# Routing tokens to experts in one go, or batch by batch

## The diff under test

The statistics, the normed rows and the router's weights get room that lives through both blocks. The statistics are closed in two turns: tiles 0 to 11 in the attention's slot 64, on VectorE, with the root on ScalarE in slot 67, and tiles 12 to 15 at the start of the experts. The first twelve tiles are also normed in slot 64. The two router loads move from the head of SP's queue in the experts to its head in the attention. TensorE turns batch b + 1 ahead of batch b's logits, into banks 0 and 1 or 2 and 3 in turn; the logits of each batch have a bank of their own (4 to 7). VectorE makes the choices batch by batch, and computes the slots of batch 0 first, then the owners, then the other batches' slots; GpSimd waits for each batch's slots before its 16 scatters. Unit 1 of the shared expert goes behind the small products.

```diff
# finish_statistics, take_root: all tiles -> a slice of tiles
+EARLY, LATE = slice(0, TILES - TB), slice(TILES - TB, TILES)
# first_attention, SP:
+            sp.dma_start(k.wr[:, :, :], chunked(i["L0_ffn_router_w"])).then_inc(k.router_loaded, 16)
+            sp.dma_start(k.wrb[:, :], everyone(i["L0_ffn_router_bias"])).then_inc(k.router_loaded, 16)
# VectorE:
-            finish_statistics(ve, k, stat)
+                if s == END:
+                    finish_statistics(ve, k, stat, EARLY)
+                    for t in range(TILES - TB):
+                        ve.tensor_scalar(k.rows[:, t, :], k.x[:, t, :], k.mean[:, t:t + 1], k.rstd[:, t:t + 1],
+                                         ALU.subtract, ALU.mult)
# ScalarE:
-            take_root(act, stat)
+                if s == END + LAG:
+                    take_root(act, stat, EARLY)
# experts, GpSimd:
-            pool.wait_ge(placed, 1)
-            pool.wait_ge(normed, TILES)
+            pool.wait_ge(normed, TB)
             pool.wait_ge(k.slots_wiped, 16 * WIPES)
             for t in range(TILES):
+                if t % TB == 0:
+                    pool.wait_ge(placed, t // TB + 1)
# VectorE: route's first half becomes choose(b), on 4 tiles each; its last part give_places(b)
+        def choose(ve, b):
+            tiles = slice(b * TB, (b + 1) * TB)
+            ve.wait_ge(logits, b + 1)
+            ve.tensor_copy(logit[:, tiles, :].rearrange("p t e -> p (t e)"),
+                           bank[:, LOGITS[b], 0:TB * EXPERTS]).then_inc(step, n.up())
...
+            for t in range(b * TB, (b + 1) * TB):
+                ve.wait_ge(step, n.now())
+                ve.tensor_tensor(seen[:, t + 1, :], seen[:, t, :], chosen[:, t, :], ALU.add).then_inc(step, n.up())
+            ve.tensor_reduce(negpeak[:, tiles], logit[:, tiles, :], AX.X, ALU.max, negate=True).then_inc(wide_made, 1)
+        def give_places(ve, b):
...
+            ve.tensor_scalar(slot[:, tiles, :], top[:, tiles, 0:TOPK], -1.0, None, ALU.add).then_inc(placed, 1)
+            for b in range(B):
+                choose(ve, b)
...
+            give_places(ve, 0)
             ve.wait_ge(counted, 3)
             ve.tensor_scalar(owner[:, :], owner_at[0:1, :], -1.0, None, ALU.add).then_inc(owners_kept, 1)
...
+            for b in range(1, B):
+                give_places(ve, b)
-            for t in range(TILES):
+            finish_statistics(ve, k, k.stat1, LATE, 1)
+            for t in range(TILES - TB, TILES):
                 ve.tensor_scalar(rows[:, t, :], k.x[:, t, :], k.mean[:, t:t + 1], k.rstd[:, t:t + 1],
# ScalarE:
+            take_root(act, k.stat1, LATE, 1)
...
-            act.wait_ge(wide_made, 1)
+            act.wait_ge(wide_made, B)
# TensorE:
+        def turn_batch(pe, b):
+            if b == B - 1:
+                pe.wait_ge(normed, TB)
+            if b >= 2:
+                pe.wait_ge(xt_ready, (b - 1) * C)
+            for c in range(C):
+                for j in range(TB):
+                    mm = transpose_features(pe, k, bank[:, 2 * (b % 2) + c, :], rows[:, b * TB:b * TB + TB, :], j, c)
+                mm.then_inc(turned, 1)
+            turn_batch(pe, 0)
             for b in range(B):
+                if b + 1 < B:
+                    turn_batch(pe, b + 1)
+                logits_of(pe, b)
             pe.wait_ge(shared_in, 16 * 3 * SHARED_TILES)
             shared_in_part(pe, 0)
-            shared_in_part(pe, 1)
...
+            shared_in_part(pe, 1)
             shared_out_part(pe, 0)
```

More of the change, by code:

```diff
@@ L87, with finish_statistics @@
 ROOT_AT, STAT_STEPS = 7, 12
-def finish_statistics(ve, k, s, turn=0):
+def finish_statistics(ve, k, s, tiles=slice(0, TILES), turn=0):
     step = s.step
-    ve.wait_ge(s.tile_done, (turn + 1) * TILES)
+    ve.wait_ge(s.tile_done, tiles.stop)
     n = Tally(turn, STAT_STEPS)
[L95 to L100, removed]
+    mean, rstd = k.mean[:, tiles], k.rstd[:, tiles]
+    half, spread, var, std, r0, r1 = (v[:, tiles] for v in (s.half, s.spread, s.var, s.std, s.r0, s.r1))
+    ve.tensor_tensor(mean, s.stats[:, tiles, 1], s.stats[:, tiles, 4], ALU.add).then_inc(step, n.up())
+    ve.tensor_tensor(half, s.stats[:, tiles, 1], s.stats[:, tiles, 4], ALU.subtract).then_inc(step, n.up())
+    ve.tensor_tensor(spread, s.stats[:, tiles, 2], s.stats[:, tiles, 5], ALU.add).then_inc(step, n.up())
@@ L101, in finish_statistics @@
     ve.wait_ge(step, n.now())
-    ve.tensor_scalar(k.mean[:, :], k.mean[:, :], 0.5, None, ALU.mult).then_inc(step, n.up())
-    ve.scalar_tensor_tensor(out=s.half[:, :], in0=s.half[:, :], scalar=0.25, in1=s.half[:, :],
+    ve.tensor_scalar(mean, mean, 0.5, None, ALU.mult).then_inc(step, n.up())
+    ve.scalar_tensor_tensor(out=half, in0=half, scalar=0.25, in1=half,
                             op0=ALU.mult, op1=ALU.mult).then_inc(step, n.up())
-    ve.tensor_scalar(s.spread[:, :], s.spread[:, :], 1.0 / D, EPS, ALU.mult, ALU.add).then_inc(step, n.up())
+    ve.tensor_scalar(spread, spread, 1.0 / D, EPS, ALU.mult, ALU.add).then_inc(step, n.up())
@@ L120, in finish_statistics, with take_root @@
     assert n.n == STAT_STEPS
     ve.wait_ge(step, n.now())
-def take_root(act, s, turn=0):
+def take_root(act, s, tiles=slice(0, TILES), turn=0):
     act.wait_ge(s.step, turn * STAT_STEPS + ROOT_AT)
-    act.activation(s.std[:, :], s.var[:, :], ACT.Sqrt).then_inc(s.root, 1)
+    act.activation(s.std[:, tiles], s.var[:, tiles], ACT.Sqrt).then_inc(s.root, 1)
+EARLY, LATE = slice(0, TILES - TB), slice(TILES - TB, TILES)
 def load_and_constants(k):
@@ L655, in route @@
             ve.wait_ge(step, n.now())
[L656 to L658 removed]
+            ve.tensor_tensor(ranked[:, tiles, 0:EXPERTS], logit[:, tiles, :],
+                             bias[:, :].unsqueeze(1).broadcast_to(mine), ALU.add).then_inc(step, n.up())
@@ L672, in route @@
+            for t in range(b * TB, (b + 1) * TB):
                 ve.wait_ge(step, n.now())
                 ve.tensor_tensor(seen[:, t + 1, :], seen[:, t, :], chosen[:, t, :], ALU.add).then_inc(step, n.up())
+            ve.tensor_reduce(negpeak[:, tiles], logit[:, tiles, :], AX.X, ALU.max, negate=True).then_inc(wide_made, 1)
+        def give_places(ve, b):
+            tiles = slice(b * TB, (b + 1) * TB)
+            mine = [P, TB, EXPERTS]
+            ve.tensor_tensor(place[:, tiles, :], seen[:, tiles, :], base[:, :].unsqueeze(1).broadcast_to(mine),
+                             ALU.add).then_inc(step, n.up())
+            ve.wait_ge(step, n.now())
+            ve.tensor_tensor(place[:, tiles, :], place[:, tiles, :], chosen[:, tiles, :], ALU.mult).then_inc(step, n.up())
+            ve.wait_ge(step, n.now())
+            for t in range(b * TB, (b + 1) * TB):
+                ve.max(top[:, t, :], place[:, t, :]).then_inc(step, n.up())
+            ve.wait_ge(step, n.now())
+            ve.tensor_scalar(slot[:, tiles, :], top[:, tiles, 0:TOPK], -1.0, None, ALU.add).then_inc(placed, 1)
@@ L829, in shared_out_part, with logits_of @@
             mm.then_inc(down_done, 1)
+        def turn_batch(pe, b):
[7 more added lines that the diff above has]
+                mm.then_inc(turned, 1)
+        def logits_of(pe, b):
+            if b == 0:
+                pe.wait_ge(k.router_loaded, 32)
+            pe.wait_ge(xt_ready, (b + 1) * C)
+            for t in range(b * TB, (b + 1) * TB):
+                for c in range(C):
+                    mm = pe.matmul(bank[:, LOGITS[b], (t % TB) * EXPERTS:(t % TB + 1) * EXPERTS],
+                                   xt[:, c, t * P:(t + 1) * P], wr[:, c, :], start=c == 0, stop=c == C - 1)
+            mm.then_inc(logits, 1)
         def turn_pair(pe, m):
```

83 lines of the change are left out of this document (32 added, 51 removed).

## What the kernel has to compute

```python
x = x + _L0_attn_ref(_layernorm(x), ...)       # 4 heads of 64, softmax over 512 keys
x = x + _L0_ffn_ref(_layernorm(x), ...)
# in _L0_ffn_ref, flat = 2048 tokens x 256:
logits = flat @ router_w                       # 64 experts
_, topk_idx = lax.top_k(logits + router_bias, 4)
topk_scores = softmax(logits) at topk_idx, made to sum to 1
routed = sum over the 4 experts of score * (silu(x wg) * (x wu)) wd      # expert width 64
shared = the same without scores, two shared experts of width 256
return routed + shared
```

## Baseline

| | us |
|---|---|
| median of 3 runs | 1820.45 (1818.64 to 1823.02) |
| profiled execution | 1826.01 |
| its span, first to last instruction | 1824.3 |
| TensorE busy | 1661.1 (91%) |
| VectorE busy | 1394.5 (76%) |
| ScalarE busy | 1240.1 (68%) |
| GpSimd busy | 1136.2 (62%) |

### Its profile

The page is one execution under the profiler, slowest core; times in us unless marked ns, Lnnn a source line. Parts: engine busy times, 40 slices in busy tenths (PEclk is TensorE's granted clock), DMA queues, the critical chain, the costliest instruction groups (busy, mean ns, idle before and its releaser), DMA issues.

```text
span 1824.3 us, 35219 instructions
## 1 busy us (share of the span) xinstructions
PE 1661.1 (91%) x13197; PEld 696.9 (38%) x13197; DVE 1394.5 (76%) x2990; ACT 1240.1 (68%) x1745; POOL 1136.2 (62%) x1077
## 2 busy tenths in 40 slices
PE   5998769899759999999998999999999899999984
PEld 3444545577523333333333333233233233233342
DVE  5666364244369777998998989999999899899835
ACT  3656211233249779998997889889889799898232
POOL 0000047467486375777777777777777777777770
PEclk9999689899869999999999999999999999999766
DMA  7500136899523021111111111111111111111120
GB/s 269 198 1 1 37 111 200 256 358 385 190 81 91 27 61 35 46 46 49 48 47 48 44 49 47 49 47 48 48 48 45 50 48 47 48 47 46 50 75 27
DMA packets 100520, 157.36 MB, mean 86 GB/s; under 512 B 23424, under 2 KB 69120, under 8 KB 100352
## 3 DMA queue, kind: packets, MB, share of 16 engines
q0 software_dynamic: 39488, 92.87, 17.3%
q1 hardware_dynamic: 43456, 45.47, 7.6%
q10 hardware_dynamic: 17408, 16.78, 2.7%
HBM read 109.94 MB, written 45.09 MB: 85 GB/s over the span
## 4 chain that ended last, share of the span: by engine, by line
PE 35%; POOL 27%; DVE 15%; issue 9%; ACT 2%; DMA 1%; DVEq 0%; POOLq 0%; ACTq 0%
POOL sgot L1119 23%; PE spre L1631 16%; DVE sunit L1231 6%; PE ssims L1641 4%; PE ebank L853 4%; POOL slot_rows L618 3%; PE ebank L840 2%; PE ebank L867 2%; DVE sprod L1266 2%; PE spre L1729 1%; DVE wqkraw L1241 1%; DVE wqkraw L1243 1%; DMA sgot<-kv_rows,wqkraw 1%; PE ebank L887 1%; POOL sgot L1097 1%
## 5 line engine op out<-in xcount | busy, mean ns | idle before, releaser
L1119 POOL DMA_INDIRECT sgot<-kv_rows,wqkraw x816 | 902.8, 1106 | 291.5 <-issue 245.0
L1631 PE MATMUL spre<-sunit,w2t 128*32 128x512 f32 x8192 | 941.3, 598 | 38.8 <-DVE sunit L1231 35.4
L1500 ACT ACTIVATE sunit<-spre,b 128x1024 f32<-128x1024 f32 x512 | 570.6, 1114 | 143.0 <-PE spre L1631 142.6
L1231 DVE TENSOR_SCALAR sunit<-hneg,hplus 128x512 f32<-128x512 f32 x1344 | 574.3, 487 | 17.6 <-PE spre L1631 11.2
L1631 PEld LDWEIGHTS spre<-sunit,w2t 128*32 128x32 f32 x8192 | 291.5, 111 | 640.2 <-issue 510.8
L1494 ACT ACTIVATE sunit<-hneg,hplus 128x512 f32<-128x512 f32 x704 | 482.3, 713 | 0.0
L1641 PE MATMUL ssims<-sunit,bands 128*32 128x512 f32 x2048 | 271.4, 596 | 0.4 <-ACT sunit L1500 0.4
L1641 PEld LDWEIGHTS ssims<-sunit,bands 128*32 128x32 f32 x2048 | 72.7, 111 | 147.3 <-issue 145.1
L594 POOL MEMSET ebefore<- 128x128 f32 x1 | 0.2, 204 | 194.8 <-POOLq L219 194.8
L793 ACT ACTIVATE epxt<-ebank 128x512 f32<-128x512 f32 x64 | 38.2, 597 | 110.2 <-DVE eyout L771 93.0
L618 POOL DMA_INDIRECT slot_rows<-erows,slot x64 | 64.1, 1002 | 67.2 <-DVE slot L697 48.0
(11 more groups left out here) (267 smaller groups left out, 1717.3 us busy)
## 6 DMA issues: line engine op xcount, KB each, us to landing
slot_rows<-blank SPq DMA_DIRECT2D x4, 4096.0 KB, 27.4
ewgu<-gate_up SPq DMA_DIRECT2D x128, 128.0 KB, 5.0
exin<-slot_rows POOLq DMA_DIRECT2D x64, 256.0 KB, 6.0
slot_out<-eyout ACTq DMA_DIRECT2D x64, 256.0 KB, 6.9
sgot<-kv_rows,wqkraw POOLq DMA_INDIRECT x816, 2.6
ewd<-L_ffn_wd SPq DMA_DIRECT2D x40, 64.0 KB, 2.5
x<-L_attn_x SPq DMA_DIRECT2D x4, 512.0 KB, 5.5
out<-sunit SPq DMA_DIRECT2D x3, 512.0 KB, 3.0
```

The costliest lines, as they stand in the source:

```text
L1119: pool.indirect_dma_start(out=got[:, n % 2, key, :], out_offset=None, in_=k.kv_rows[n // TB][:, :], in_offset=bass.IndirectOffsetOnAxis(ap ...
L1231: ve.tensor_scalar(out, a, c, 0.0, ALU.add, ALU.max).then_inc(on_vector, 1)
L1500: act.activation(unit2[:, t % 2, 2 * h:2 * h + 2, :], pre[:, h, :, :], ACT.Relu, bias=b2[:, 0:1]).then_inc(hidden, 1)
L1631: mm = pe.matmul(pre[32 * g:32 * g + 32, h, c % 2, :], k.w2t[:, 32 * (g % 2):32 * (g % 2) + 32], unit1[:, t % R, 2 * c + g // 2, :], start ...
```

## Expected

The prediction took one serial line from the attention's end through router, choices and 64 scatters as the bound. First scatter 21.0 us earlier less 0.6 for scatters gave 20.4, so 1820.45 became 1800.0 us, range 1794 to 1807.

## Measured

Change in run time: -1.2%.

The changed kernel takes 1798.42 us in the median (1792.87 to 1803.59, 6 runs), the kernel before 1819.93 beside it (1818.09 to 1823.02): ratio 0.9875, 95% interval 0.9852 to 0.9899, or 18 to 27 us less. The forecast was 1800.0, with a range of 1794 to 1807.

What follows compares the result with a forecast made beforehand.

Steps and rivals of the forecast that it cites:

- logits before 210: Sign at TensorE's router batches that would show the forecast wrong; it had the logits ending near 215 at clock 0.50.
- main case: TensorE's clock stays at 0.50 through the four batches, logits end at 215.3, time 1800.0; chance 0.68.
- the clock rival: TensorE's clock rises among the batches, VectorE binds, counts at 217.2, 3.1 us earlier, time 1797; chance 0.17.
- Norming in the attention's end: Closing and norming twelve tiles fits VectorE's 9.46 us idle time; next block starts 2.36 us earlier, cover 0.3 us.
- TensorE: Turning ahead removes the 0.69 us wait per batch; at clock 0.50 logits end at 215.3 against 222.9 before.
- Choosing per batch: VectorE's choices take 4.4 us per batch; last counts at 220.3 instead of 237.65, 17.2 us gained up to there.
- Counts to slots: Base 0.6 us faster, at 223.6; one batch's slots take 1.75 us instead of 4.9; first scatter 225.7, 21.0 us earlier.
- Scatters: GpSimd's 64 scatters keep number and order; VectorE's later slots beside them cost 0.6 us, or 2.5 by the skill's rule.
- Shared expert: TensorE's output starts 15.8 us earlier; last addition at 312.7, so cover before the expert rows shrinks from 6.8 to 2.2 us.

Runs made afterwards that it cites:

- e1: The changed kernel once more, no edit: 1792.39 us, ratio 0.9862 to the kernel before.
- e3: The changed kernel, with statistics closed at the attention's end but all 16 rows normed in the experts' block: 1798.65 us, ratio 0.9901 to the kernel before.
- e8: The changed kernel with each batch turned right ahead of its own logits, second look: 1800.64 us (one run).
- e2: The changed kernel with each batch turned right ahead of its own logits, first look: 1800.57 us, ratio 0.9897 to the kernel before.
- e10: The changed kernel with unit 1 of the shared expert again ahead of the small products: 1804.56 us, ratio 0.9890 to the kernel before.
- e4: The changed kernel with the slots of all batches computed in one go ahead of the first scatter: 1799.04 us, ratio 0.9914 to the kernel before.
- e9: The kernel before with one part alone, batch b + 1 turned ahead of batch b's logits: 1811.57 us, ratio 0.9940 to the kernel before.
- e12: The changed kernel with bias added straight from the logits' bank, ScalarE copying logits, and tile 0's slots first: 1801.53 us, ratio 0.9880 to the kernel before.
- e5: The changed kernel with the choices of all 16 tiles made in one go after the last logits: 1798.29 us, ratio 0.9892 to the kernel before.

## Review

### Why the prediction was right, and where it was not

The time was as forecast, and so was the path: the first scatter moved, 64 scatters followed at nearly their old pace, and the end followed. One step failed, and some terms were off. By its own sign, "logits before 210", the prediction's main case was wrong: they ended well before. What came was the clock rival, and that 1798.42 lies so near to 1800.0 is in part luck: the rival's time, 1797, is only 3 us away, less than executions of one kernel differ.

- *Norming in the attention's end*: hidden as worked out. In this profile no cover is left; in e1 VectorE still had 1.59 us idle time behind the twelve rows. Its worth, by e3, is 4.3 us: 2.6 at the block's start (2.36 forecast; the boundary took 0.33 instead of 0.54) and 1.7 for the rows that TensorE no longer waits for.
- *TensorE*, the step that failed: I took the clock as 0.50 through all four batches, logits to 215.3. It rose, and they ended at 206.2. The rival that I gave 0.17 had it right, with counts at 217.2 (216.1 measured) and VectorE binding. In all eleven profiles with turns ahead the clock reached 1.00 by the end of the second batch's logits; with gaps it stayed at 0.50 in the kernel before and in e8, and rose in the third batch in e2. The row that I held against the rival showed the clock with gaps, and said nothing of how it does without. By the Trainium skill, TensorE: Matmul & The Clock Gate, section "The HAM clock gate", "activity releases the throttle"; the eleven profiles agree, but with TensorE busy 5.31 of 6.00 us and gaps the clock stayed at 0.50, so the sentence alone does not decide between the forecast and this rival.
- *Choosing per batch*: 4.33 us for a batch, 4.4 forecast. The straight line between operation sizes was good (0.42 on 256).
- *Counts to slots*: the 0.6 us for products at the higher clock did not come. They followed a pause of 6.51 us again, because TensorE was done early; count to base took 3.8 as before. e10 (3.1) and e2 (2.9) show the 0.7 to 0.9 us that a clock kept up would give. Slots of one batch took 1.72 (1.75), but the first scatter began 0.9 us after them instead of 0.3. It is 0.9 in e4 too, where GpSimd waits once for all slots, so the waits per batch are not the reason; why is open.
- *Scatters*: 0.6 us longer, as taken, but that the later slots cost it is not shown: e4, with no slots beside the scatters, has the same 64.7. The 2.5 us worked out by the Trainium skill, SBUF — State Buffer, section "Who interferes with whom", did not come; that section also says that `tensor_tensor`, which these operations are, was not seen to stall DMA. Of the first eight scatters two longer ones (1.26 and 1.17, at 222.58 and 224.14) fell beside VectorE's later slots, which ended at 227.45; two (1.32 and 1.22, at 229.43 and 232.33) came after them.
- *Shared expert*: output 19.6 us earlier (15.8), because it hangs on the base, which came 3.7 us earlier than forecast. The cover is 5.5 us (2.2; 306.30 against 308.52 and 3.3 until the rows are taken), since from the first output to the last addition it took 78.1 us instead of 80.7: that output and the gates behind it ran at the higher clock (1.99 instead of 3.78, 1.88 instead of 2.74).

Together the expert rows came 23.5 us earlier instead of 20.4, and the three groups in which the changed kernel ran beside the one before show 20 to 26 us between medians. By parts, undone one at a time: norming 4.3, turns ahead 1.7 to 5.6, choices 3.6, slots 3.1, in sum 13 to 17 of the 24 us. I take the rest as shared between them: the turns ahead save more in the kernel before (9.3 us, e9) than here. That once the clock is up choosing per batch saves less is argued, not shown by a run of its own.

### What to carry to other kernels

Where a clock or another state can change with the gaps that an edit closes, a row measured with the gaps does not price the work without them; work out both levels, and which engine binds at each. Read the gain at the first event that the change moves and that all the rest hangs on; when the executions of one kernel differ by more than the effect, such a place in the profile decides what the time cannot. An engine that runs dry early can give back part of it: here the small products behind a pause of 6.51 us ran at the low clock again.

### What was not expected of the hardware

Without gaps the time to the rise differed from profile to profile: 3.4 us after the first turn in the changed kernel, some 9 in e9, and in e12 the clock had not fallen at all over a pause of 2.96 us (window of its first turns, clock third from the end):

```profile
192.66:195.00 2.34, 2.16 (x16) 1.97 (x16) 1.63 (x12) 1.13 (x4) 1.40 (x11) 1.00 0.27 78
```

Unit 1 of the shared expert, behind the small products, brings the clock up again (3.78, then 2.05 us for its two gate groups), and in the changed kernel the first output finds it up: 1.99 us, against 3.78 in e10. That is not certain either: with unit 1 in the same place the first output took 3.65 us in e5 and 3.05 in e12, where the clock fell after a pause of 1.86 us.
